# Four-layer conditioned sequence kernel: in layers 2 and 3 the attention output is read out for eight heads at once instead of four

## The chip, the cores and the metric

The kernel runs on one core of a Trainium2 chip, in one launch. The metric is device time in microseconds (us), and lower is better. Before the change three runs took 500.25, 498.73 and 500.51 us, with a median of 500.25 us.

Names used below: TensorE (PE) is the matmul engine, and PEld are its weight loads. VectorE is DVE, ScalarE is ACT, GpSimd is POOL, and SyncE (SP) issues the DMAs. Each engine works through its own instructions in the order in which the program gives them, and semaphores make one wait for another. PSUM is the memory that TensorE writes to, in eight banks of 128 partitions by 512 fp32 columns.

## The reference: what is computed

The input is four sequences of 256 tokens with 128 features, and a condition vector for each. Four layers follow one another; the code numbers them 0 to 3:

- layer 0: a transformer block with 16 heads of width 64, its norm shifted and scaled by the condition, then a GELU MLP;
- layer 1: a graph attention over the first 20 tokens;
- layer 2: attention with 16 heads of width 8 between two conditioned norms;
- layer 3: causal attention with 16 heads of width 8, then a GELU MLP.

The change concerns layers 2 and 3. Their attention is this:

```python
# layer 2, D = 128, 16 heads of width 8
energy = jnp.einsum('bhqd,bhkd->bhqk', q, k)
att = jax.nn.softmax(energy, axis=-1) / D ** 0.5
out = jnp.einsum('bhqk,bhkd->bhqd', att, v)
out = jnp.moveaxis(out, 1, 2).reshape(B, N, D) @ Wp.T + bp

# layer 3, causal, 16 heads of width 8
scores = jnp.where(causal, jnp.einsum('bhqd,bhkd->bhqk', q, k) * scale, -jnp.inf)
out = jnp.einsum('bhqk,bhkd->bhqd', jax.nn.softmax(scores, axis=-1), v)
x = x + gt_a * (out @ Wproj + bproj)
```

## The kernel before

The four sequences (b = 0 to 3) go through the layers one behind the other. There are twelve attentions, three layers by four sequences, and they form the heavy chain of work. Everything else is "light" work: norms, projections, MLPs, layer 1, and the making of queries and keys. The function `schedule` puts both into a list of ticks by fixed rules, and each engine's program is written by walking the same list. So the order of the instructions on every engine is fixed when the kernel is built. On TensorE a tick's heavy part comes first; on the other engines the light part does.

An attention takes 26 steps of two ticks. The next one may begin when this one has issued its 16 heads of scores, at step 16, so the end of one lies beside the beginning of the next. For layers 2 and 3 one step does the following for several heads at once, each at another stage:

1. TensorE computes the scores of head i, queries on the partitions (L1443 in layer 2, L1447 and L1449 in layer 3), into one of two score banks.
2. VectorE takes the negated maximum over the keys (L1121 in layer 2, L1118 in layer 3). Behind every fourth head it splits the four maxima into two bf16 parts (L1146, L1148, tile `m`).
3. TensorE transposes `m` (L1472), ScalarE copies the result (L909, `mT`), and GpSimd spreads it into the operand of the second scores (L714, tile `big`).
4. TensorE computes the scores again with keys on the partitions and the maxima already subtracted (L1489, L1491), and ScalarE takes the exponential of them into tile `pt` (L917).
5. Behind every fourth head TensorE multiplies `pt` by the values (L1538). A head has 32 partitions of the output bank: 8 rows of output, and rows of sums from ones that pad the values. Four heads fill the 128 partitions, 256 columns wide. Two banks take turns.

Then comes the read of that bank, here called the read-out, which the change is about. It consists of four operations, two of VectorE and two of ScalarE in turn:

- VectorE copies the row of sums of each head over its 32 partitions (L1154, a shuffle, `rden<-psum`),
- ScalarE takes the logarithm (L931) and then exp of its negative (L933), which is the reciprocal,
- VectorE multiplies the bank by it into tile `oT` (L1162, here called the product) and raises `o_done`.

One tick of another head's work lies between the shuffle and the product. An attention has four read-outs, at its steps 12, 16, 20 and 24, called first to fourth below. TensorE waits for `o_done` at two places: when it writes again to an output bank, and in the projection (L1609), where each chunk of four heads is one matmul of 256 columns against the padded output weights. `project` issues its chunks in three ticks: chunks 0 and 1, then 2, then 3. It begins at the earliest beside the last steps of the attention, so its last tick can stand right behind the fourth read-out's product.

The same queues carry light work. ScalarE writes `hL` (L877) and the first parts of queries and keys (L995); VectorE computes their remainders (L1326, `room`), behind which TensorE makes the values (L1728).

The functions that the diff touches, as they were:

## Time and profile before

| | |
|---|---|
| median of three runs | 500.25 us (498.73 to 500.51) |
| the profiled execution | 498.17 us |
| its span, first to last instruction | 496.4 us |
| TensorE busy | 410.4 us (83%) |
| VectorE busy | 310.9 us (63%) |
| ScalarE busy | 280.1 us (56%) |
| GpSimd busy | 175.7 us (35%) |
| mean granted TensorE clock | 0.965 of full speed |

All later numbers are from the one profiled execution, whose times are counted from the start of its span. Layers 2 and 3 take the time from about 277 us to 482 us, and what follows is the last sequence's MLP. The busy shares are means over stages with different limits. A timeline row gives start, duration, engine, line, what is written and read, and in brackets how long the engine had been idle before it and which instruction ended that.

### The profile page before, as it was taken

Reading aid. Unit: us, or ns where it says so; the run is one execution under the profiler, and the core shown is the slowest. Engines: PE = TensorE matmul, PEld = TensorE weight load, DVE = VectorE, ACT = ScalarE, POOL = GpSimd, SP = SyncE. Lnnn points to the kernel's source line nnn. Section 1 sums busy time; section 2 is a strip of 40 time slices with the busy share of each in tenths; the row PEclk is TensorE's granted clock in tenths of the full one; section 3 lists DMA queues with packets and bytes.
Section 4 is the critical chain, followed back from the end, with each engine's and each line's share of the span. In section 5 each row is a group of like instructions: output and inputs, shape, how many; then the busy total and the mean of one; then the engine's idle time right before and its main releaser. Section 6 shows DMA issues by size and latency. Waiting matters only on the chain. (4 is left out here: it accounts for less than half of the span.)

```text
span 496.4 us, 9353 instructions
## 1 busy us (share of the span) xinstructions
PE 410.4 (83%) x3196; PEld 261.3 (53%) x3196; DVE 310.9 (63%) x846; ACT 280.1 (56%) x596; POOL 175.7 (35%) x226
## 2 busy tenths in 40 slices
PE   4767788898889998889988788787688889799965
PEld 4534454555546555455545455445355666666644
DVE  4656776764573455726475766867688877675621
ACT  2333344375453846346755776456568566877754
POOL 7503211331263331774379222723133322321210
PEclk9999899999999999999997989879899999999997
DMA  6860033000000000120013030001222313210000
GB/s 160 303 61 2 9 30 48 1 1 1 0 1 2 1 1 12 45 73 2 0 33 85 13 101 27 3 1 41 87 75 87 96 34 98 82 59 12 3 12 11
DMA packets 34527, 21.25 MB, mean 43 GB/s; under 512 B 22832, under 2 KB 31408, under 8 KB 34096
## 3 DMA queue, kind: packets, MB, share of 16 engines
q1 hardware_dynamic: 34480, 20.65, 16.1%
q8 instruction: 26, 0.43, 0.4%
q14 instruction: 21, 0.17, 0.1%
HBM read 16.97 MB, written 3.67 MB: 42 GB/s over the span
## 5 line engine op out<-in xcount | busy, mean ns | idle before, releaser
L917 ACT ACTIVATE pt<-psum 128x512 f32<-128x512 f32 (+1 forms) x192 | 106.2, 558 | 95.5 <-PE psum L1514 47.2
L1121 DVE TENSOR_REDUCE negm<-psum 128x2 f32<-128x512 f32 x128 | 84.6, 683 | 38.5 <-PE psum L1443 24.7
L703 POOL TENSOR_TENSOR pairsum<-pt 128x256 f32<-128x256 f32 x64 | 46.8, 732 | 143.6 <-ACT pt L917 140.2
L714 POOL COPY big<-mT 32x1024 bf16<-32x1024 bf16 x32 | 33.2, 1038 | 119.4 <-ACT mT L909 119.0
L1489 PE MATMUL psum<-big 128*128 128x256 bf16 (+1 forms) x256 | 50.8, 268 | 4.8 <-POOL big L714 3.7
L1118 DVE TENSOR_REDUCE negm<-psum 128x3 f32<-128x384 f32 x64 | 34.8, 554 | 15.1 <-PE psum L1449 14.4
L1509 PE MATMUL psum<-big 64*128 64x256 f32 x256 | 40.1, 404 | 2.5 <-ACT pt L917 2.4
L1162 DVE TENSOR_TENSOR oT<-psum,rden 128x256 f32<-128x256 f32 x64 | 26.5, 415 | 18.8 <-ACT rden L933 18.2
L1538 PE MATMUL psum<-pt,room 128*64 128x256 f32 x256 | 35.6, 400 | 0.0
L1412 PE MATMUL psum<-hT,pt 128*128 128x256 f32 x128 | 33.3, 396 | 1.4 <-DVE negm L1121 1.3
L1538 PE MATMUL psum<-pt,vpad 128*32 128x256 f32 (+1 forms) x512 | 32.5, 373 | 1.6 <-DVE oT L1162 1.6
L1097 DVE COPY big<-psum 128x512 f32<-128x512 f32 x32 | 22.0, 688 | 18.0 <-PE psum L1412 17.7
L1041 DVE SCALAR_TENSOR_TENSOR xT<-psum,mods_all,xb 128x256 f32<-128x256 f32 x20 | 9.7, 483 | 37.1 <-PE psum L1609 18.7
L1489 PEld LDWEIGHTS psum<-big 128*128 128x128 bf16 x256 | 24.1, 100 | 14.3 <-ACT pt L917 5.4
L1443 PE MATMUL psum<-big 72*128 72x256 bf16 x128 | 26.3, 289 | 3.9 <-DMA big<-scratch 2.4
L789 POOL TENSOR_SCALAR xb<-xT,mods_all 128x256 f32<-128x256 f32 x24 | 22.3, 930 | 17.8 <-DVE xT L1041 16.5
L1447 PE MATMUL psum<-big 72*128 72x128 bf16 (+1 forms) x128 | 25.3, 249 | 3.5 <-DVE negm L1118 3.2
L1412 PEld LDWEIGHTS psum<-hT,pt 128*128 128x128 f32 x128 | 22.8, 192 | 9.7 <-issue 5.1
L1509 PEld LDWEIGHTS psum<-big 64*128 64x128 f32 x256 | 19.9, 190 | 13.1 <-ACT pt L917 5.8
L885 ACT CAST room<-big 128x512 bf16<-128x512 f32 x32 | 19.2, 613 | 11.9 <-DVE big L1097 11.8
L933 ACT ACTIVATE rden<-rden,zero 128x256 f32<-128x256 f32 x48 | 24.4, 509 | 1.6
L1449 PE MATMUL psum<-mask_qk,identb 128*128 128x128 bf16 x128 | 25.0, 220 | 0.0
(184 smaller groups left out, 858.9 us busy)
## 6 DMA issues: line engine op xcount, KB each, us to landing
big<-scratch SPq DMA_DIRECT2D x96, 96.0 KB
scratch<-room SPq DMA_DIRECT2D x48, 64.0 KB, 2.0
adj_s<-adj SPq DMA_DIRECT2D x16, 110.0 KB, 3.7
w0s<-w SPq DMA_DIRECT2D x1, 1536.0 KB, 8.3
w3s<-w SPq DMA_DIRECT2D x1, 1088.0 KB, 10.9
room<-wqk SPq DMA_DIRECT2D x2, 512.0 KB, 6.3
xT<-x_t SPq DMA_DIRECT2D x4, 128.0 KB, 2.2
w1s<-w SPq DMA_DIRECT2D x1, 512.0 KB, 8.9
```

The costliest lines, as they stand in the source:

```text
L703: nc.gpsimd.tensor_tensor(pairsum[:, u % SUM_RING, :], pt[:, pt_slot(u), 0:T], pt[:, pt_slot(u), T:2 * T], ALU.add).then_inc(pairsum_ready, 1)
L714: nc.gpsimd.tensor_copy(stacks[SHIFT_ROW:128, b % ROOMS, 0, GH * g:GH * (g + 1), :], mT[SHIFT_ROW:128, at % 2, :].unsqueeze(1).broadcast_t ...
L917: nc.scalar.activation(pt[:, pt_slot(u), 0:width], psum[:, ST_BANK + u % 2, 0:width], ACT.Exp, scale=EXP_SCALE[layer]).then_inc(pt_ready, 1)
L1118: ins = nc.vector.tensor_reduce(negm[:, g, :, j], bk[:, 0:384].rearrange("p (n k) -> p n k", n=NT + 1), AX_X, ALU.max, negate=True)
L1121: ins = nc.vector.tensor_reduce(negm[:, g, 0:NT, j], bk.rearrange("p (q k) -> p q k", q=NT), AX_X, ALU.max, negate=True)
L1162: nc.vector.tensor_tensor(oT[:, b % ROOMS, c, :], psum[:, O_BANK + o % 2, 0:T], rden[:, o % 2, :], ALU.mult).then_inc(o_done, 1)
L1412: ins = nc.tensor.matmul(s_bank("G", n, b)[:, s * T:(s + 1) * T], wqk0t[:, s, 128 * n:128 * (n + 1)], hT0[:, b % H_ROOMS], start=True, sto ...
L1443: ins = nc.tensor.matmul(bk[:, q * T:(q + 1) * T], lhs, keys, start=True, stop=True)
L1447: nc.tensor.matmul(bk[:, at:at + (q + 1) * 128], lhs, keys[:, 0:(q + 1) * 128], start=True, stop=False)
L1489: ins = nc.tensor.matmul(dst, lhs, rhs[:, q0:T], start=True, stop=(layer == 2))
L1509: nc.tensor.matmul(psum[:, ST_BANK + h % 2, k * T:(k + 1) * T], qk0[half, b % ROOMS, h // 2, 1, k * 128:(k + 1) * 128], qk0[half, b % ROOM ...
L1538: ins = nc.tensor.matmul(bk[at:at + m, qk:T], lhs, pt[:, pt_slot(u_base + h), k * T:(k + 1) * T - qk], start=(k == 0), stop=(k == NT - 1))
```

## The change

In layers 2 and 3 an output bank now takes eight heads before it is read: heads 0 to 3 (and 8 to 11) in columns 0 to 255 and heads 4 to 7 (12 to 15) in columns 256 to 511. There are two read-outs in an attention instead of four, at steps 16 and 24, each with the same four operations 512 columns wide. `HEADS_PER_CHUNK` keeps a projection chunk at four heads. The projection's ticks now hold chunk 0, chunk 1, and chunks 2 and 3 together. Layer 0 keeps its operations.

```diff
-HEADS_PER_O = {0: 2, 2: 4, 3: 4}
+HEADS_PER_O = {0: 2, 2: 8, 3: 8}
+HEADS_PER_CHUNK = {0: 2, 2: 4, 3: 4}
...
-PROJECT_CHUNKS = {0: [(0, 3), (3, 6), (6, 8)], 2: [(0, 2), (2, 3), (3, 4)], 3: [(0, 2), (2, 3), (3, 4)]}
+PROJECT_CHUNKS = {0: [(0, 3), (3, 6), (6, 8)], 2: [(0, 1), (1, 2), (2, 4)], 3: [(0, 1), (1, 2), (2, 4)]}
...
-        rden = sb("rden", [128, 2, T])
+        rden = sb("rden", [128, 2, 2 * T])
...
-                            nc.scalar.activation(rden[:, o % 2, :], sums, ACT.Ln).then_inc(lnsum_ready, 1)
+                            width = T if layer == 0 else 2 * T
+                            nc.scalar.activation(rden[:, o % 2, 0:width], sums, ACT.Ln).then_inc(lnsum_ready, 1)
                             act.wait_ge(lnsum_ready, o + 1)
-                            nc.scalar.activation(rden[:, o % 2, :], rden[:, o % 2, :], ACT.Exp, scale=-1.0,
+                            nc.scalar.activation(rden[:, o % 2, 0:width], rden[:, o % 2, 0:width], ACT.Exp, scale=-1.0,
                                                  bias=(lnd if layer == 2 else zero)[:, 0:1]).then_inc(rden_ready, 1)
...
-                            nc.vector.stream_shuffle(rden[:, o % 2, :], psum[:, O_BANK + o % 2, 0:T], [DH] * 32
+                            nc.vector.stream_shuffle(rden[:, o % 2, :], psum[:, O_BANK + o % 2, :], [DH] * 32
                                                      ).then_inc(sums_ready, 1)
...
-                            nc.vector.tensor_tensor(oT[:, b % ROOMS, c, :], psum[:, O_BANK + o % 2, 0:T],
-                                                    rden[:, o % 2, :], ALU.mult).then_inc(o_done, 1)
+                            n = HEADS_PER_O[layer] // HEADS_PER_CHUNK[layer]
+                            nc.vector.tensor_tensor(oT[:, b % ROOMS, n * c:n * (c + 1), :].rearrange("p c t -> p (c t)"),
+                                                    psum[:, O_BANK + o % 2, 0:n * T], rden[:, o % 2, 0:n * T], ALU.mult
+                                                    ).then_inc(o_done, 1)
...
-                        m = 128 // hpo
+                        m = 128 // hpc
...
-                                at = m * (h % hpo)
+                                at = m * (h % hpc)
...
-                                ins = nc.tensor.matmul(bk[at:at + m, qk:T], lhs,
+                                c0 = (h % hpo) // hpc * T
+                                ins = nc.tensor.matmul(bk[at:at + m, c0 + qk:c0 + T], lhs,
...
-                    chunks = H // HEADS_PER_O[layer]
+                    chunks = H // HEADS_PER_CHUNK[layer]
...
-                        pe.wait_ge(o_done, O_BASE[layer, b] + last)
+                        pe.wait_ge(o_done, O_BASE[layer, b] + (last * HEADS_PER_CHUNK[layer] - 1) // HEADS_PER_O[layer] + 1)
```

The list of ticks is the same. On VectorE, at the end of the third attention of layer 3, the read-outs stood behind the maxima of every fourth head:

```order
698 L1154 STREAM_SHUFFLE rden<-psum 128x256 [waits pt_used]
699 L1118 TENSOR_REDUCE negm<-psum 128x3 [waits s_full]
700 L1162 TENSOR_TENSOR oT<-psum,rden 128x256 [waits rden_ready]
701 L1118 TENSOR_REDUCE negm<-psum 128x3 [waits s_full] x2
702 L1135 TENSOR_TENSOR negm<-negm 128x4 [waits mT_full,max_done]
703 L1146 CAST m<-negm 128x2x4 [waits max_joined]
704 L1148 TENSOR_TENSOR m<-negm,m 128x2x4 [waits negm_hi]
705 L1118 TENSOR_REDUCE negm<-psum 128x3 [waits s_full]
706 L1154 STREAM_SHUFFLE rden<-psum 128x256 [waits pt_used]
707 L1118 TENSOR_REDUCE negm<-psum 128x3 [waits s_full]
708 L1162 TENSOR_TENSOR oT<-psum,rden 128x256 [waits rden_ready]
```

The same stretch of VectorE now, where the lines have moved by two or three (L1118 is L1120, L1154 is L1156, L1162 is L1165):

```order
663 L1120 TENSOR_REDUCE negm<-psum 128x3 [waits s_full] x4
664 L1137 TENSOR_TENSOR negm<-negm 128x4 [waits mT_full,max_done]
665 L1148 CAST m<-negm 128x2x4 [waits max_joined]
666 L1150 TENSOR_TENSOR m<-negm,m 128x2x4 [waits negm_hi]
667 L1120 TENSOR_REDUCE negm<-psum 128x3 [waits s_full]
668 L1156 STREAM_SHUFFLE rden<-psum 128x512 [waits pt_used]
669 L1120 TENSOR_REDUCE negm<-psum 128x3 [waits s_full]
670 L1165 TENSOR_TENSOR oT<-psum,rden 128x512 [waits rden_ready]
```

The third read-out is gone from between the maxima, and the fourth stands where it stood, twice as wide. On ScalarE the logarithms and exponentials go and widen in the same way.

On TensorE, at the projection of the same attention, before:

```order
1265 L1609 MATMUL psum<-oT,wproj3s 128x256 [waits o_done,pads_in,vpad_ready]
1266 L1609 MATMUL psum<-oT,wproj3s 128x256
1267 L1489 MATMUL psum<-big 128x256 [waits pt_ready]
1268 L1491 MATMUL psum<-mask_kq,identb 128x128
1269 L1489 MATMUL psum<-big 128x128
1270 L1491 MATMUL psum<-mask_kq,identb 128x128
1271 L1609 MATMUL psum<-oT,wproj3s 128x256 [waits o_done]
1272 L1447 MATMUL psum<-big 128x128 [waits mT_ready]
1273 L1449 MATMUL psum<-mask_qk,identb 128x128
1274 L1447 MATMUL psum<-big 128x256
1275 L1449 MATMUL psum<-mask_qk,identb 128x128
1276 L1609 MATMUL psum<-oT,wproj3s 128x256 [waits o_done]
```

And now (L1609 is L1614):

```order
1265 L1614 MATMUL psum<-oT,wproj3s 128x256 [waits o_done,pads_in,vpad_ready]
1266 L1493 MATMUL psum<-big 128x256 [waits pt_ready]
1267 L1495 MATMUL psum<-mask_kq,identb 128x128
1268 L1493 MATMUL psum<-big 128x128
1269 L1495 MATMUL psum<-mask_kq,identb 128x128
1270 L1614 MATMUL psum<-oT,wproj3s 128x256 [waits o_done]
1271 L1451 MATMUL psum<-big 128x128 [waits mT_ready]
1272 L1453 MATMUL psum<-mask_qk,identb 128x128
1273 L1451 MATMUL psum<-big 128x256
1274 L1453 MATMUL psum<-mask_qk,identb 128x128
1275 L1614 MATMUL psum<-oT,wproj3s 128x256 [waits o_done]
1276 L1614 MATMUL psum<-oT,wproj3s 128x256
```

One matmul has moved from ahead of the second scores to behind the last wait for `o_done`, which is now a wait for chunks 2 and 3 together.

## Rows read from the trace of the kernel before

**Rows 1.** Windows of the late attentions: busy us (instructions), granted clock, DMA share, GB/s
```profile
core 0: us, PE busy (x) PEld busy (x) DVE busy (x) ACT busy (x) POOL busy (x), PEclk, DMA share, GB/s
277.00:482.00 205.00, 169.52 (x1586) 112.06 (x1586) 144.80 (x435) 139.08 (x306) 60.00 (x62) 0.96 0.17 49
300.00:345.00 45.00, 35.95 (x275) 21.83 (x276) 32.02 (x89) 24.24 (x53) 16.57 (x21) 0.89 0.05 13
```

**Rows 2.** Groups by shape: count | busy us, mean ns of one | idle before, releasers
```profile
L917 ACT ACTIVATE pt<-psum 128x512 f32<-128x512 f32 x128 | 75.5, 594 | 84.5 <-PE psum L1514 47.2 <-PE psum L1549 26.8 <-PE psum L1489 9.7
...
L917 ACT ACTIVATE pt<-psum 128x384 f32<-128x384 f32 x64 | 30.8, 486 | 10.9 <-PE psum L1491 10.1
...
L931 ACT ACTIVATE rden<-rden 128x256 f32<-128x256 f32 x32 | 13.1, 410 | 2.5 <-DVE rden L1154 2.4
L933 ACT ACTIVATE rden<-rden,zero 128x256 f32<-128x256 f32 x48 | 24.4, 509 | 1.6
...
L1121 DVE TENSOR_REDUCE negm<-psum 128x2 f32<-128x512 f32 x128 | 84.6, 683 | 38.5 <-PE psum L1443 24.7 <-PE psum L1461 13.4
L1118 DVE TENSOR_REDUCE negm<-psum 128x3 f32<-128x384 f32 x64 | 34.8, 554 | 15.1 <-PE psum L1449 14.4
...
L1154 DVE STREAM_SHUFFLE rden<-psum 128x256 f32<-128x256 f32 x32 | 14.2, 443 | 0.0
L1162 DVE TENSOR_TENSOR oT<-psum,rden 128x256 f32<-128x256 f32 x64 | 26.5, 415 | 18.8 <-ACT rden L933 18.2 <-DVE bias L1243 0.4
```

**Rows 3.** Waits between 277 and 482 us: us in total, times, longest
```profile
DVE oT L1162 <- ACT rden L933: 11.9, 21, 1.4
...
PE psum L1472 <- DVE m L1148: 3.7, 6, 1.0
```

**Rows 4.** Timeline, last read of an attention of layer 3 and the projection behind it
```profile
459.54 0.45 DVE L1154 STREAM_SHUFFLE rden<-psum 128x256 f32<-128x256 f32 x1
...
460.08 0.41 ACT L931 ACTIVATE rden<-rden 128x256 f32<-128x256 f32 x1
...
460.52 0.51 ACT L933 ACTIVATE rden<-rden,zero 128x256 f32<-128x256 f32 x1
...
461.07 0.42 DVE L1162 TENSOR_TENSOR oT<-psum,rden 128x256 f32<-128x256 f32 x1 [0.34 <-ACT rden L933]
...
461.94 0.65 PE L1609 MATMUL psum<-oT,wproj3s 128*128 128x256 f32 x2
462.42 0.27 PE L1489 MATMUL psum<-big 128*128 128x256 bf16 x1
```

**Rows 5.** Timeline, two second reads whose product stands ahead of TensorE's next work
```profile
379.79 0.71 PE L1728 MATMUL psum<-w3s,hL 128*128 128x128 f32 x4 [1.13 <-DVE room L1326]
...
424.77 0.42 DVE L1162 TENSOR_TENSOR oT<-psum,rden 128x256 f32<-128x256 f32 x1 [1.14 <-ACT rden L933]
...
427.16 0.17 DVE L1148 TENSOR_TENSOR m<-negm,m 128x8 bf16<-128x8 f32 x1
...
427.47 0.27 PE L1472 MATMUL psum<-identb,m 128*128 128x128 bf16 x2 [0.58 <-DVE m L1148]
```

**Rows 6.** Timeline of TensorE behind two first reads
```profile
375.89 0.27 PE L1472 MATMUL psum<-identb,m 128*128 128x128 bf16 x2 [0.50 <-DVE m L1148]
...
396.30 0.41 PE L1386 MATMUL psum<-ident,xT 128*128 128x128 f32 x2 [0.76 <-DVE xT L1081]
```

**Rows 7.** Timeline, the last attention's third and fourth read
```profile
478.22 0.51 ACT L933 ACTIVATE rden<-rden,zero 128x256 f32<-128x256 f32 x1
478.63 0.47 ACT L917 ACTIVATE pt<-psum 128x384 f32<-128x384 f32 x1
...
479.25 0.86 PE L1538 MATMUL psum<-pt,vpad 128*32 128x256 f32 x16 [1.62 <-DVE oT L1162]
...
480.23 0.44 DVE L1154 STREAM_SHUFFLE rden<-psum 128x256 f32<-128x256 f32 x1
...
481.70 0.42 DVE L1162 TENSOR_TENSOR oT<-psum,rden 128x256 f32<-128x256 f32 x1 [1.02 <-ACT rden L933]
...
482.18 0.70 PE L1609 MATMUL psum<-oT,wproj3s 128*128 128x256 f32 x2 [0.58 <-DVE oT L1162]
```

More of the change, by code:

```diff
@@ L895, in attention @@
                 def attention(layer, b):
-                    width = NT * T if layer != 3 else T + 128
+                    pt_width = NT * T if layer != 3 else T + 128
                     for i in range(STEPS):
@@ L916, in attention @@
                                 act.wait_ge(g_full, H // 2 * B)
-                            nc.scalar.activation(pt[:, pt_slot(u), 0:width], psum[:, ST_BANK + u % 2, 0:width],
+                            nc.scalar.activation(pt[:, pt_slot(u), 0:pt_width], psum[:, ST_BANK + u % 2, 0:pt_width],
                                                  ACT.Exp, scale=EXP_SCALE[layer]).then_inc(pt_ready, 1)
@@ L1426, in attention @@
                 def attention(layer, b):
-                    hpo = HEADS_PER_O[layer]
+                    hpo, hpc = HEADS_PER_O[layer], HEADS_PER_CHUNK[layer]
                     if layer != 0:
@@ L1546, in values @@
                         for h in heads:
-                            at = m * (h % hpo)
+                            at = m * (h % hpc)
                             u = u_base + h
```

## The prediction, made before the run

> **What bounds the kernel now.** I read the windows of the stretch that the change touches first, then the durations by shape, the waits there, and last the timeline of all 32 read-outs. Between 277 and 482 us TensorE is busy for 169.5 of 205 us, VectorE for 144.8 and ScalarE for 139.1 [rows 1]. None is full, yet all orders are fixed, so the time is made by TensorE's 35 us of pauses and by what ends them. The read-out has a place in this. VectorE stood in front of the product, waiting for ScalarE's exponential, 21 times for 11.9 us [rows 3]; everything queued behind the product on VectorE, the next maxima and the tile `m`, is late with it. TensorE waits for `m` (3.7 us in six waits [rows 3]), for norms and for remainders that stand in the same queue. So I ask at each read-out whether it lies on TensorE's path, not how busy an engine is.
>
> **Durations of the wide operations.** None of the four was seen at 512 columns. ScalarE's exponential from PSUM takes 594 ns at 512 columns and 486 at 384, VectorE's maximum 683 and 554 [rows 2]: 0.84 and 1.01 ns a column. 256 more columns are thus 0.22 us on ScalarE and 0.26 on VectorE. From 410, 509, 443 and 415 ns [rows 2] I get 0.63 us for the logarithm, 0.72 for the exponential, 0.70 for the shuffle and 0.67 for the product. The other bound is twice the narrow one (0.82, 1.02, 0.89, 0.83), if nothing of a duration were fixed; I take the slopes, since both come from the same engines and type. Each wide read-out replaces two: ScalarE saves 2 x 0.92 - 1.35 = 0.49 us and VectorE 2 x 0.86 - 1.37 = 0.35. Over 16 wide read-outs that is 7.8 us of ScalarE and 5.6 us of VectorE taken off. But one read-out from shuffle to product becomes longer by 0.22 + 0.22 + 0.26 us, and by up to 0.26 more where the logarithm started right behind the shuffle: 0.7 to 0.95 us.
>
> **a. The projection behind the fourth read-out.** Before, near the end of layer 3's third attention, the shuffle starts at 459.54, the logarithm at 460.08, the exponential at 460.52, and the product ends at 461.49; the last chunk starts at 461.94, without a wait [rows 4]. Now the shuffle ends at 460.24, the logarithm runs from 460.29, the exponential from 460.94, the product from 461.69 to 462.36, and the wait for chunks 2 and 3 ends near 462.4. TensorE comes to it earlier than before, about 461.5, since one matmul of 0.48 us (461.94 to 462.42 [rows 4]) has moved behind the wait, and so it stands for 0.9 us. Then it has two matmuls: 462.4 + 0.96 = 463.4 instead of 462.42. That is +1.0 us, and nothing covers it, because TensorE runs on there without a pause. The pattern is found five times, at about 364, 387, 410, 437 and 460 us; at the first of them the old matmul started right with the product's end, so it costs 1.4. Sum +5.4 us. In layer 2's first two attentions light work separates the projection from the product, so nothing is added there.
>
> **b. Wide read-outs in front of something that TensorE waits for.** At the second read-out of layer 3's second attention the product had waited 1.14 us for ScalarE; behind it came the maxima, `m` at 427.16, and TensorE's transposes at 427.47 after 0.58 us of idling for `m` [rows 5]. The shuffle was early, so the chain grows by 0.7, and TensorE with it. At 379.79 the same stands before the values of the next attention: TensorE idled 1.13 us for the remainder L1326 [rows 5], queued behind the product. I count five such places, 0.4 to 0.7 us each, 3.1 us in all. At two more, ScalarE's wider pair alone delays a copy that TensorE waits for (`wT` near 323 us, `hL` near 401), 0.45 each. Sum +4.0 us. Other second read-outs fall into pauses with another cause, a DMA at 352 us among them, and count nothing.
>
> **c. The end.** ScalarE's exponential of the third read-out (478.22) stood just ahead of the last head's `pt` at 478.63, and TensorE's last group started at 479.25 [rows 7]. With that read-out gone the last `pt` comes earlier, less the 0.43 us that the wide second one puts in front of the same queue: the group starts 0.45 us sooner. Then the fourth chain, from 480.23 to 482.12 [rows 7], is serial: 0.26 + 0.22 + 0.22 + 0.26 = 0.95 us longer, and the projection has two matmuls behind it instead of one, 0.45 more. Sum +0.95 us, with nothing beside it.
>
> **d. What the removed read-outs give back.** First and third read-outs vanish: 0.7 us of VectorE's queue and 0.9 of ScalarE's, and the product's wait. TensorE gains only what it stood for. At 375.89 it idled 0.50 us for `m`, at 396.30 0.76 us for a norm's result behind the product [rows 6]. Site by site, capped by the pause: layer 2's first attention 1.5 us, second 1.15, third 0.6, fourth 0.9; layer 3's 1.3, 0.9, 0.4 and 0.3. Sum -7.0 us. In layer 3 the cap binds: near 459 us GpSimd's spread and the scores behind it come to the same time as `m` did, and of 0.76 us taken out of VectorE only 0.1 shortens the period.
>
> The moved matmul and the fewer waits for a free output bank cost nothing more: with two banks of eight heads the write of one waits for a read-out two earlier, which is long over. DMAs and GpSimd's program are unchanged.
>
> **Sum.** 5.4 + 4.0 + 0.95 - 7.0 = +3.3 us. The profiled execution took 498.17 us, its span 496.4 and 1.8 outside it, and would become 501.5. The median lies 2.1 us above the profiled execution; with that I forecast 503.5 us.
>
> The Trainium skill, Perfetto Trace Analysis, "Optimizing Scalar/DVE Operations", has rules for both sides. It says that larger operations improve throughput if the engine is saturated, by an overhead of about 125 ns for VectorE on PSUM and 93 for ScalarE on SBUF: an estimate by that is 32 x 0.125 + 32 x 0.093 = 7 us of engine time. And it says that where ScalarE and VectorE are not saturated but cause bubbles on others, smaller pieces may finish sooner. The busy times of rows 1, 71% and 68% of the window, speak for the second.
>
> **Rivals.**
>
> *Faster: the queues decide.* VectorE is packed without a gap in parts of layer 2 (about 367 to 376 us), and every 0.7 us taken out of it there comes back. If the narrow places of (d) give their full 0.7 rather than the capped value (16 x 0.7 = 11.2 us), and half of (a) is covered because everything ahead of the projection arrives earlier, the sum is 5.4/2 + 4.0 + 0.95 - 11.2 = -3.5 us: 496.7 us. For it: 21 of 32 products waited [rows 3], so the read-outs are on VectorE's path. Against it: TensorE's pauses behind first and third read-outs are mostly shorter than 0.7. It decides from the point where pauses behind removed read-outs add up to more than 10.4 us. Beside it stands the Trainium skill, VectorE: DVE Perf Modes, "The TRN2 errata", which advises tiles of 512 elements or more so that the fixed cost is paid once; by that rule alone the change is a gain.
>
> *No change: slack on both sides.* After a stall of (a) VectorE, ScalarE and GpSimd are ahead and later small pauses shrink by what was lost. Half of (a) and (b) is then returned: 2.7 + 2.0 + 0.95 - 7.0 = -1.3 us, 499 us, and if the gains are 6 rather than 7, 500 us. For it: TensorE has pauses of 0.3 us in every fourth head there. Against it: these pauses are waits on loops that start from TensorE itself, so they move with it.
>
> *Much slower: the clock.* Between 300 and 345 us, where TensorE pauses most, the granted clock was 0.89 [rows 1]: part of that stretch ran at the lower of its two levels (1.2 instead of 2.4 GHz). If the new stalls bring such a stretch in layer 3 too, a tenth of another 45 us is lost: +4.5 on top, 508 us. Against it: each stall is under 1 us.
>
> *The change doesn't do what it says:* if the wide shuffle or product cost twice the narrow one, VectorE saves nothing and each chain is 0.3 us longer: +3 us over the ten places of (a) and (b), 506.5 us.
>
> **From this to the numbers.** A measurement can tell about 0.5% (2.5 us) of this kernel from no change, so "same" is 497.75 to 502.75. My forecast case has 0.50, of which I put 0.38 above that bound and 0.12 below it, since 503.5 lies close to it; the clock and the doubled operations together 0.08, slower; no change 0.22, nearly all same; the queues 0.20, nearly all faster. That gives faster 0.21, same 0.33, slower 0.46. The range goes from 497.0 us, which takes in no change and the upper part of the fast case, to 507.0, which takes in the longer durations; the forecast case's own range is 501 to 506.
>
> **What would show it.** Shuffle and product near 0.70 and 0.67 us, logarithm and exponential near 0.63 and 0.72, sixteen each. At the five projections an idle time of TensorE of 0.6 to 1 us ended by the product, where there was none. Longer waits for `m` at second read-outs, shorter or none behind the places of the first and third. The last projection about 0.95 us later against the last group's start. VectorE's busy time 5.6 us lower and ScalarE's 7.8. I am wrong if TensorE's waits for VectorE's products stay under 2 us in sum, or if its pauses for `m` and norms shrink by more than 10 us.

## The result and the profile after

The changed kernel takes 504.09 us (median of 20 runs, 501.01 to 507.04), the kernel before 498.93 us (20 runs, 496.37 to 503.82). The ratio is 1.0086 with a 95% interval of 1.0063 to 1.0109: slower by 4.3 us (3.1 to 5.4). The plain difference of the two medians is 5.2 us; where this text says +4.3 us it goes by the ratio. The forecast was +3.3 us and slower, so the prediction was right in sign and somewhat low in size.

The profiled execution has a span of 500.5 us where it had 496.4. First the shapes, in the same columns as [rows 2]:

```profile
L1156 DVE STREAM_SHUFFLE rden<-psum 128x512 f32<-128x512 f32 x16 | 11.7, 730 | 0.0
L1165 DVE TENSOR_TENSOR oT<-psum,rden 128x512 f32<-128x512 f32 x16 | 11.0, 690 | 14.6 <-ACT rden L935 14.6
L933 ACT ACTIVATE rden<-rden 128x512 f32<-128x512 f32 x16 | 10.0, 625 | 3.1 <-DVE rden L1156 3.1
L935 ACT ACTIVATE rden<-rden,zero 128x512 f32<-128x512 f32 x8 | 5.8, 722 | 0.3
L935 ACT ACTIVATE rden<-rden,lnd 128x512 f32<-128x512 f32 x8 | 5.8, 722 | 0.3
```

Sixteen of each, at 0.73, 0.69, 0.63 and 0.72 us, where 0.70, 0.67, 0.63 and 0.72 were forecast. In these durations the merge saves engine time: 14.2 + 13.5 - 11.7 - 11.0 = 5.0 us on VectorE and 7.7 us on ScalarE (the 32 narrow products by themselves took 13.5 us; the 26.5 of [rows 2] are those of layer 0 too). The busy line of the changed kernel's page shows less (share of the span, instructions):

```profile
PE 408.8 (82%) x3196; PEld 260.5 (52%) x3196; DVE 308.4 (62%) x798; ACT 275.4 (55%) x564; POOL 175.7 (35%) x226
```

VectorE lost 2.5 us of busy time and ScalarE 4.7. The reason can be read where two instructions follow one another without a wait:

```profile
424.23 0.73 DVE L1156 STREAM_SHUFFLE rden<-psum 128x512 f32<-128x512 f32 x1
424.86 0.54 DVE L1120 TENSOR_REDUCE negm<-psum 128x3 f32<-128x384 f32 x1
...
427.17 0.69 DVE L1165 TENSOR_TENSOR oT<-psum,rden 128x512 f32<-128x512 f32 x1 [1.38 <-ACT rden L935]
427.78 0.55 DVE L1120 TENSOR_REDUCE negm<-psum 128x3 f32<-128x384 f32 x1
```

The next instruction starts 0.63 us behind the wide shuffle's start and 0.61 behind the wide product's, about 0.1 us before they end. Before, the same two pairs were 0.33 and 0.34 us apart, for durations of 0.44 and 0.42:

```profile
422.26 0.44 DVE L1154 STREAM_SHUFFLE rden<-psum 128x256 f32<-128x256 f32 x1
422.59 0.55 DVE L1118 TENSOR_REDUCE negm<-psum 128x3 f32<-128x384 f32 x1
...
425.11 0.55 DVE L1118 TENSOR_REDUCE negm<-psum 128x3 f32<-128x384 f32 x1
```

So for the queue a wide operation is worth 0.62 us and two narrow ones 0.67; for whoever waits for the result it is worth its whole duration. On ScalarE the exponential and its successor overlap by 0.09 us as well, at either width. Each instruction that is removed takes such an overlap with it, so the busy time falls by less than the sum of the durations: on ScalarE 32 instructions times 0.09 us are 2.9 us, and 7.7 - 4.7 = 3.0. The Trainium skill, Perfetto Trace Analysis, "Optimizing Scalar/DVE Operations", says of its per-instruction overheads (about 125 ns for VectorE on PSUM) that the profiled latency holds about twice as much, since the half that waits for the write's acknowledgement runs beside the next instruction. The rows agree: the overlap is 0.08 to 0.11 us, at 256 and at 512 columns alike.

The waits between 277 and 482 us, beside [rows 3]:

```profile
DVE oT L1165 <- ACT rden L935: 13.1, 13, 1.8
...
PE psum L1614 <- DVE oT L1165: 4.4, 5, 1.2
...
PE psum L1476 <- DVE m L1150: 3.3, 7, 0.9
```

The middle row is new. It stands for the five projections. The one that [rows 4] showed without a wait now reads:

```profile
462.99 0.73 DVE L1156 STREAM_SHUFFLE rden<-psum 128x512 f32<-128x512 f32 x1
...
463.76 0.63 ACT L933 ACTIVATE rden<-rden 128x512 f32<-128x512 f32 x1 [0.20 <-DVE rden L1156]
...
464.42 0.72 ACT L935 ACTIVATE rden<-rden,zero 128x512 f32<-128x512 f32 x1
...
465.17 0.69 DVE L1165 TENSOR_TENSOR oT<-psum,rden 128x512 f32<-128x512 f32 x1 [0.99 <-ACT rden L935]
...
465.92 1.13 PE L1614 MATMUL psum<-oT,wproj3s 128*128 128x256 f32 x4 [0.80 <-DVE oT L1165]
```

From the shuffle's start to the product's end there are now 2.87 us where there were 1.95, and TensorE stands 0.80 us for it. The second read-out and the first read-out's place, where [rows 5] and [rows 6] had 0.58 and 0.50 us:

```profile
430.14 0.27 PE L1476 MATMUL psum<-identb,m 128*128 128x128 bf16 x2 [0.94 <-DVE m L1150]
```
```profile
376.43 0.27 PE L1476 MATMUL psum<-identb,m 128*128 128x128 bf16 x2 [0.29 <-DVE m L1150]
```

And the end, beside [rows 7]:

```profile
482.65 0.86 PE L1543 MATMUL psum<-pt,vpad 128*32 128x256 f32 x16 [0.69 <-ACT pt L918]
...
486.58 1.13 PE L1614 MATMUL psum<-oT,wproj3s 128*128 128x256 f32 x4 [2.01 <-DVE oT L1165]
```

From the start of TensorE's last group to the end of the last projection there are 5.06 us where there were 3.63, by the start and the end of these instructions in the two traces.

**A table of drift.** ScalarE's copy `mT` comes at 32 places in every version, once for each four heads. Taking the start of each from the timeline of two executions, and subtracting, tells in which stretch a version falls behind. The table gives the change of that difference, us, from each `mT` to the next, in time of the kernel before; "chain, old" and "chain, new" are the last two experiments below, and "first wide, later" is the one with one wide read-out whose product stands a step later.

```
stretch (before)        what is there         after   chain,old  chain,new  first wide, later
387-393                 projection            +1.01    +0.58      +1.02      +0.01
393-398                 first read-out        -0.48     0.00       0.00      -0.48
398-404                 second                +0.43    -0.01       0.00      +0.42
404-410                 third                 -0.85    -0.01      -0.01      -0.01
410-416                 projection            +1.19    +0.60      +1.01      +0.01
416-423                 first                 -0.46    -0.01       0.00      -0.47
423-428                 second                +0.69     0.00       0.00      -0.36
428-436                 third                 -0.47     0.00       0.00      -0.01
436-443                 projection            +1.02    +0.59      +1.01       0.00
443-451                 first                 -0.46     0.00       0.00      -0.45
451-455                 second                +0.70     0.00       0.00      +0.23
455-459                 third                 -0.09    -0.01       0.00      +0.03
459-466                 projection            +0.96    +0.58      +0.99      -0.17
466-474                 first                 -0.42     0.00       0.00      -0.42
474 to the last group   third                 -0.51     0.00      -0.01      +0.42
last group to the last projection's end       +1.43    +0.97      +1.41       0.00
```

Before 371 us two executions also differ by the granted clock, and single stretches can't be put down to the change there. Twelve and fourteen us of before and of after:

```profile
320.00:332.00 12.00, 9.26 (x84) 5.41 (x81) 7.22 (x21) 7.13 (x15) 4.59 (x6) 0.72 0.01 1
348.00:362.00 14.00, 9.73 (x80) 5.14 (x72) 9.36 (x28) 8.09 (x19) 3.00 (x3) 0.88 0.25 75
```
```profile
320.00:332.00 12.00, 9.76 (x72) 5.55 (x73) 6.37 (x17) 6.55 (x13) 3.57 (x5) 0.57 0.01 2
348.00:362.00 14.00, 9.61 (x96) 5.31 (x93) 10.49 (x31) 8.64 (x19) 3.66 (x4) 1.00 0.30 81
```

The clock is the number behind the five busy times: 0.72 and 0.57 in the first stretch, 0.88 and 1.00 in the second. By the drift of `mT` the changed kernel lost 1.5 us between 321 and 330 us and won 1.7 between 349 and 360, which nearly cancels; how much of each the clock made isn't separated. From 371 to 484 us the clock was 1.00 in both.

### The profile page after: what moved, and what is told of

Same layout as the page of the kernel before. It is cut to its first block and busy times, and to the rows that moved or that the text cites. A ratio compares the mean times of both kernels' runs of the same rounds, so it can differ in the third digit from the quotient of the medians.

```text
span 500.5 us, 9257 instructions
## 1 busy us (share of the span) xinstructions
PE 408.8 (82%) x3196; PEld 260.5 (52%) x3196; DVE 308.4 (62%) x798; ACT 275.4 (55%) x564; POOL 175.7 (35%) x226
## 5 line engine op out<-in xcount | busy, mean ns | idle before, releaser
L1120 DVE TENSOR_REDUCE negm<-psum 128x3 f32<-128x384 f32 x64 | 35.3, 556 | 15.5 <-PE psum L1453 14.7
L1165 DVE TENSOR_TENSOR oT<-psum,rden 128x256 f32<-128x256 f32 (+1 forms) x48 | 24.1, 502 | 21.2 <-ACT rden L935 20.8
L886 ACT CAST room<-big 128x512 bf16<-128x512 f32 x32 | 19.1, 612 | 11.7 <-DVE big L1099 11.6
L1465 PE MATMUL psum<-room 64*128 64x256 bf16 x128 | 12.8, 276 | 13.3 <-DVE big L1099 7.7
## 6 DMA issues: line engine op xcount, KB each, us to landing
w3s<-w SPq DMA_DIRECT2D x1, 1088.0 KB, 10.4
```

The costliest lines, as they stand in the source:

```text
L1120: ins = nc.vector.tensor_reduce(negm[:, g, :, j], bk[:, 0:384].rearrange("p (n k) -> p n k", n=NT + 1), AX_X, ALU.max, negate=True)
```

## Experiments

Ratios are to the kernel before, run on the same chip in the same session, with 95% intervals; 1% is 5.0 us. Each kernel ran 12 times, those with the later projection and the last one 6 times.

**By layer.** The read-out's width is taken from a table of group sizes for each layer instead of one number; with [8, 8] in both layers the instructions are those of the changed kernel.

```diff
-HEADS_PER_O = {0: 2, 2: 8, 3: 8}
+O_GROUPS = {0: [2] * 8, 2: [8, 8], 3: [4] * 4}      # the second kernel: 2: [4] * 4, 3: [8, 8]
```

Layer 2 alone, expected: 

> Eight heads per output bank and the new projection ticks in layer 2 alone; layer 3 reads out every four heads as before. My theory is that the time is a sum of local delays on TensorE: read from the two traces, the point where layer 3's first attention is under way (TensorE's transposes at 398.00 us before, 399.24 after) stands +1.2 us later, of which layer 3's own first removed read-out had already given back about 0.9. So this kernel should be +2.1 us against before (ratio 1.004). The rival, slack on both sides, makes the two layers' delays cover each other: then this alone or layer 3 alone would show the whole +4.3 us and the other nothing.

Layer 3 alone, expected: 

> The same in layer 3 alone. By the sum of local delays +4.3 - 2.1 = +2.2 us against before (ratio 1.0045): three stalls at projections of 1 us, three second read-outs of 0.7 to 0.9, the end about 0.5 to 0.95, less 0.4 to 0.9 for each removed first or third read-out. By the rival 0 or +4.3.

Measured: 1.0028 [0.9991, 1.0065] for layer 2 alone, 1.0047 [1.0010, 1.0085] for layer 3 alone. That is +1.4 and +2.3 us, expected at +2.1 and +2.2, and their sum, 1.0075, is near the 1.0086 of both. The loss isn't in one layer, and neither layer by itself gains; the first interval takes in no change.

**By half.** The wide read-out for the first eight heads only, with the projection's old places, and for the last eight only, with the new ones.

```diff
+O_GROUPS = {0: [2] * 8, 2: [8, 4, 4], 3: [8, 4, 4]}  # the second kernel: [4, 4, 8]
```

First half, expected: 

> Heads 0 to 7 of each attention of layers 2 and 3 are read out together, heads 8 to 11 and 12 to 15 apart as before, and the projection's ticks are the old ones. The stalls at the projections and the longer end must be gone, with the gains of the removed third read-out; what stays is the wide second read-out (+5 to 6 us by the two traces) less the removed first one (-3.5). By my theory +2 us against before (ratio 1.004). If the stalls at the projections are the whole loss, as a rival has it, this is faster than before by the gains, about -3 us (0.994).

Second half, expected: 

> Heads 0 to 3 and 4 to 7 are read out apart as before, heads 8 to 15 together, with the new projection ticks. This keeps the five stalls at the projections (+5.4 us) and the longer end (+0.5 to 0.95), and the gains of the removed third read-out (-3 to -4). By my theory +2.5 us (ratio 1.005), and this and the kernel with the first half wide add up to the whole change, +4.3. If VectorE's queue is what counts and the projections' stalls are covered, it is -3 us.

Measured: 1.0016 [0.9981, 1.0052] and 1.0077 [1.0039, 1.0115]. The last eight heads, whose read-out the projection waits for, hold nearly the whole loss. The first half is not resolved from zero. Expected were 1.004 and 1.005, both inside the intervals, and the sum, 1.0093, is near the whole change again.

The drift decides between a sum of local delays and slack that covers them more sharply than these ratios. From 371 us on each of the four kernels shows, to 0.02 us, the changed kernel's steps where it has the same edit, and zero elsewhere. Layer 3 alone has +1.20 at its first projection (410-416) and -0.46 and +0.70 behind it, and 0.00 in all stretches before 393. Layer 2 alone is at 0.00 from 393 to 459. The first half wide has the steps of the first and second read-outs alone, the second half wide those of the third and of the projections. At the last group, where both halves have a share, they are +0.42 and -0.93, which is the -0.51 of the changed kernel. Two stretches differ. The first half wide loses 1.37 us at 376-382 instead of 0.69, where its granted clock was 0.57 (383 to 387 us in its own time). And layer 2 alone and the first half wide each win 0.13 us at 459-466.

**The moved matmul by itself.** The kernel before with the projection's new places.

```diff
-PROJECT_CHUNKS = {..., 2: [(0, 2), (2, 3), (3, 4)], 3: [(0, 2), (2, 3), (3, 4)]}
+PROJECT_CHUNKS = {..., 2: [(0, 1), (1, 2), (2, 4)], 3: [(0, 1), (1, 2), (2, 4)]}
```

Expected: 

> The kernel before with the projection's ticks of the change: chunk 0, chunk 1, chunks 2 and 3. Read-outs stay at four heads. In the trace of before TensorE reached the last chunk 0.3 to 0.5 us after the product had ended; it now reaches it 0.48 us earlier, so the wait is nearly nothing and the same matmuls are issued. I expect +0.2 us in the body and +0.45 at the end, where the moved matmul stands behind the wait with nothing beside it: +0.5 us (ratio 1.001). If the moved matmul were the larger part of the five stalls, as a rival has it, +3 us (1.006).

Measured: 1.0001 [0.9969, 1.0034]. Alone it costs nothing that the ratio can resolve. Its trace shows what was expected: +0.02, +0.19, +0.03 and +0.07 us at the last four projections and +0.43 at the end, 0.7 us in all.

**The projection one tick later.** If TensorE stands at the projection because the product is late, a tick more would give the product time. The same edit in the changed kernel and in the kernel before. It does more than that: the constant holds for every layer, so by the list of ticks the four projections of layer 0 move as well, those of layer 2's first two attentions stay where they are, and from layer 2's third projection on all norms, queries and keys come a tick later too.

```diff
-PROJECT_EARLY = 2
+PROJECT_EARLY = 1
```

In the changed kernel, expected: 

> The changed kernel with each projection one tick later (PROJECT_EARLY 1 instead of 2), so that one more head's scores stand between the wide product and chunks 2 and 3. If the stalls there are waits for the product's longer chain, they go, and with them about 4 us: +0.5 us against before (ratio 1.001), the end unchanged. If TensorE's time there is its own (the rival: the pause would turn up elsewhere, since the norm and the next queries and keys are a tick later too) it stays at +4 us.

In the kernel before, expected: 

> The control of the last one: the kernel before with each projection one tick later. There was no wait for the product at the projections, so nothing is to be had; the norms behind the projections come a tick later. 0 to +1 us (ratio 1.000 to 1.002). If a later projection is a gain by itself, this shows it, and the gain of the changed kernel is not the stall's.

Measured: 1.0200 [1.0137, 1.0263] and 1.0148 [1.0097, 1.0200]. Both expectations failed, and as a test of the stall the pair doesn't count for much, since more than half of the loss in the two profiles is not at the places it was made for: by the `mT` at 276 us, ahead of layers 2 and 3, the kernel before had lost 3.9 us of its 7.1 by the edit, and the changed one 3.8 of its 6.0. In the stretch from 213 to 226 us alone it was 2.9 and 1.3. At layers 2 and 3 the pause at the first five projections did shrink, from 4.4 to 2.7 us in sum, but others grew in its place; TensorE's waits between 277 and 487 us in the changed kernel with the edit:

```profile
PE psum L1733 <- DVE room L1330: 8.1, 6, 2.3
PE psum L1493 <- POOL big L715: 7.3, 10, 1.4
PE psum L1476 <- DVE m L1150: 4.6, 8, 1.0
...
PE psum L1614 <- DVE oT L1165: 2.7, 5, 0.6
```

Without it the first three were 6.7, 5.1 and 3.3. In the kernel before, which never stood at these projections, the edit alone raised the waits for `big` from 3.7 to 7.1 us. Behind the later projection TensorE pauses longer for the maxima and for `big`:

```profile
395.38 1.13 PE L1614 MATMUL psum<-oT,wp2s 128*128 128x256 f32 x4 [0.53 <-DVE oT L1165]
...
399.48 0.23 PE L1451 MATMUL psum<-big 72*128 72x128 bf16 x1 [0.57 <-DVE negm L1120]
...
401.27 0.27 PE L1493 MATMUL psum<-big 128*128 128x256 bf16 x1 [0.78 <-POOL big L715]
```

In the changed kernel without the edit the two last pauses are 0.26 and 0.34 us (at 395.38 and 396.96). Why the earlier layers lose, and how the rest divides, the runs don't show.

**The product later.** VectorE waits in front of the product of the second read-out, and the next group's maxima are behind it. Here the product stands one step later, behind two maxima.

```diff
-                        o = o_at(layer, i - 1)
+                        o = o_at(layer, i - 1) if layer == 0 or i == STEPS - 1 else o_at(layer, i - 2)
```

Expected: 

> The changed kernel with the product of the second (first wide) read-out one step later on VectorE, so that the chain shuffle, logarithm, exponential has one more head's work beside it. The product of the fourth read-out stays where it is. If the cost at second read-outs is VectorE standing in front of the product (0.6 to 1.4 us of idling each in the trace of after), most of it goes: -3 to -4 us against the changed kernel, ratio 1.001 against before. If the cost is ScalarE's 1.35 us block in front of the exponentials and copies, it stays: 1.008.

Measured: 1.0070 [1.0036, 1.0105]. The expected recovery didn't come: against 1.0086 the gain is too small to resolve. In the drift, the second read-outs near 425 and 453 did turn from +0.69 and +0.70 to -0.37 and +0.22, but the one near 380 stayed at +0.75 and the one near 401 at +0.43, and the projections stayed at +1.0 to +1.2. The one near 380 shows that moving the product is no cure there. These are rows of the next kernel, whose product is moved too:

```profile
378.97 0.88 DVE L1346 SCALAR_TENSOR_TENSOR room<-psum,zero,room 128x256 f32<-128x256 f32 x2 [0.50 <-ACT room L1007]
379.76 0.68 DVE L1181 TENSOR_TENSOR oT<-psum,rden 128x512 f32<-128x512 f32 x1
...
379.90 0.71 PE L1750 MATMUL psum<-w3s,hL 128*128 128x128 f32 x4 [1.52 <-DVE room L1346]
...
382.46 0.27 PE L1492 MATMUL psum<-identb,m 128*128 128x128 bf16 x2 [0.24 <-DVE m L1160]
```

The remainder no longer stands behind the product, but now it waits 0.50 us for its first part on ScalarE, which stands behind the wide logarithm and exponential. And the product now stands in front of `m`, for which TensorE pauses again. Of the 0.76 us that this kernel loses there, 0.36 had come by the start of the values (L1750).

**One wide read-out, product later.** What the pieces above leave as the best version: the first eight heads wide, that product a step later, the last eight heads and the projection as before; in both layers, and in layer 3 alone.

```diff
                         o = o_at(layer, i - 1)
+                        if o is not None and O_GROUPS[layer][o] == 8 and i < STEPS - 1:
+                            o = None
+                        late = o_at(layer, i - 2)
+                        if late is not None and O_GROUPS[layer][late] == 8:
+                            o = late
```

In both layers, expected: 

> In layers 2 and 3 the first eight heads end in one read-out of 512 columns (step 16), the last eight in two of 256 as before, the projection's matmuls at their old places; and the product of the wide read-out stands one step later on VectorE than in the changed kernel. The half change without the moved product gave 1.0016 [0.998, 1.005]. My theory (a wide second read-out costs about 0.7 us because TensorE waits for the shift m of the next group behind the product; with the product a step later that is about zero or a gain of 0.4, as the kernel with both products later showed at 423 and 451): 499 to 501 us beside a before of about 499.5, ratio 1.000 to 1.001, and the pause for m of the group at the second read-outs falls from 0.9 to under 0.5 us. Rival (it was not VectorE's order but the longer chain itself, or ScalarE's block, that costs there): the ratio stays at 1.002 to 1.003.

In layer 3 alone, expected: 

> Layer 2 as before the change; in layer 3 alone the first eight heads end in one read-out of 512 columns, its product a step later, the last eight heads in two of 256 and the projection at its old places. My theory: four attentions that gain the dropped first read-out (0.4 to 0.5 us each in the drift of the changed kernel) and lose nothing at the second: 1 to 2 us faster than before, ratio 0.997 (0.995 to 0.999). Rival: the drop of the first read-out only moves a wait, ratio 1.000 to 1.001; a gain under 0.5% may not be told from none.

Measured: 0.9984 [0.9948, 1.0019] and 0.9986 [0.9952, 1.0021]. The first came out below the time expected, the second as expected, and neither can be told from the kernel before. The last column of the table shows the mechanism in the first of them: each dropped first read-out gives 0.42 to 0.48 us, and the wide second ones in the table cost 0.42, -0.36 and 0.23, not 0.43, 0.69 and 0.70 (the one near 380, ahead of the table, costs 0.76); TensorE's pause for `m` near 427 us, 0.94 in the changed kernel, is gone. In the last attention the wide pair on ScalarE takes 0.42 back before the last group starts. From 371 us on that is 0.9 us won in the profile, 0.2%, less than these runs resolve.

**The chain by itself.** The kernel before, with four read-outs; only the four operations of the fourth run on 512 columns. The second 256 columns are leftovers in the bank and of no use. The first kernel has the projection's old places, the second the new ones.

```diff
+def wide_at(layer, i):
+    return 2 * T if layer != 0 and o_at(layer, i) == 3 else T
...
-                            nc.scalar.activation(rden[:, o % 2, :], sums, ACT.Ln)
+                            nc.scalar.activation(rden[:, o % 2, 0:wide], sums, ACT.Ln)
```

The exponential, shuffle and product are widened in the same way.

Old places, expected: 

> The kernel before with one thing changed: in layers 2 and 3 the four operations of the fourth read-out (shuffle, logarithm, exponential, product) run on 512 columns instead of 256; the second half of each is of no use and is used by nothing. Number of operations, banks and the places of the projection's matmuls stay. Each chain is longer by 0.29+0.21+0.22+0.26 = 0.98 us by the durations of the changed kernel. My theory (the projection has about 0.5 us of slack before the change, and then each us of chain is a us of TensorE): about +0.5 us at four projections, +0.9 at the first, +0.95 at the end: +3 to +5 us, ratio 1.006 to 1.010. Rival (the loss is in the two matmuls that the changed kernel must issue after the product, not in the chain): +1 us, from the end alone, ratio 1.002. Second rival (the durations count twice, on ScalarE's and VectorE's order as well): +8 us, 1.016.

New places, expected: 

> As the kernel with the fourth chain at 512 columns, and in addition the projection's matmuls at the places of the changed kernel (1, 1, 2 instead of 2, 1, 1), which by themselves cost nothing (ratio 1.0001). My theory: the two costs are not a sum, since with the second pair of heads on the last place nothing stands on TensorE between its last other work and the wait: the stall is about the whole 1.0 us (first 1.4): +5 to +7 us, ratio 1.010 to 1.014, and TensorE's waits at the projection for oT are 1.0 to 1.3 us each. Rival (the place of the matmul is nothing in either case): as the kernel with the old places, within 0.2%.

Measured: 1.0104 [1.0073, 1.0135] and 1.0133 [1.0078, 1.0188], the first at the upper end of what was expected. The profiles are sharper than the ratios. The projection near 465 us with the old places, and with the new:

```profile
463.72 1.08 PE L1617 MATMUL psum<-oT,wproj3s 128*128 128x256 f32 x4
464.92 0.65 PE L1617 MATMUL psum<-oT,wproj3s 128*128 128x256 f32 x2
466.22 0.70 PE L1617 MATMUL psum<-oT,wproj3s 128*128 128x256 f32 x2 [0.37 <-DVE oT L1169]
```
```profile
464.80 0.65 PE L1617 MATMUL psum<-oT,wproj3s 128*128 128x256 f32 x2
465.56 0.65 PE L1617 MATMUL psum<-oT,wproj3s 128*128 128x256 f32 x2
467.29 1.13 PE L1617 MATMUL psum<-oT,wproj3s 128*128 128x256 f32 x4 [0.79 <-DVE oT L1169]
```

In the table the first loses 0.58 to 0.60 us at each projection and nothing anywhere else, and 0.97 at the end; the second 0.99 to 1.02 and 1.41. At the first projection (360-366), ahead of the table, it is 0.97 and 1.41. Summed over all five and the end that is 4.3 and 6.8 us, or 0.9% and 1.4%, near the two ratios. So at four places the longer chain (+0.98 us) costs 0.6, because 0.4 us of slack lay behind the old place; and the moved matmul, which alone costs 0.02 to 0.19 us there, takes this slack away. At the end there was no slack: chain and matmul cost 0.97 and 0.43 by themselves, and 1.41 together. The rival that put the loss on the matmuls, not the chain, is out (it gave 1.002 for the first kernel), and so is the one that let the durations count twice (1.016).

## Why the prediction was right, point by point

- *Durations.* Right to 0.03 us (the shuffle 0.73, forecast 0.70). The doubled durations of the fourth rival are out.
- *a, five projections, +5.4 us.* Right. Measured +1.0, +1.2, +1.0 and +1.0 at the last four; at the first (360 to 366 us) the pause is 1.23 us and the drift +1.6, and in the chain kernel with the new places +1.4. In sum 5.8. The two chain kernels show both halves of the argument, the chain and the matmul behind the wait.
- *b, wide read-outs in front of TensorE's needs, +4.0 us.* The size is right where it can be read: +0.69 near 380 (376 to 382 us), +0.43 near 401, +0.69 near 425 and +0.70 near 453, forecast at 0.4 to 0.7. The mechanism is shown near 425 and 453, where moving the product takes the loss away or most of it. The `hL` place near 401 keeps its 0.42 when the product moves, as a delay by ScalarE must. Near 380 it is only half right: the prediction saw the remainder behind the product alone, but ScalarE's wider pair holds it too, for about half of the loss, and the moved product delays `m` by the rest. The `wT` place near 323 can't be judged: the clock there was 0.57 against 0.72.
- *c, the end, +0.95 us.* Measured -0.51 until the last group and +1.43 behind it, +0.92 in sum; forecast -0.45 and +1.40. Up to the last projection's end the two profiles differ by 4.8 us; the span grew by only 4.1, mostly since the last MLP matmuls took 1.89 us instead of 2.62 in that execution (the granted clock was 0.99 beside 0.73).
- *d, what is given back, -7.0 us.* From 371 us on -3.8 to the last `mT`, where the shares of layer 2's last attention and of layer 3 had been forecast at 3.8. By attention it is 0.55, 1.33, 0.93, 0.55 and 0.42, forecast 0.9, 1.3, 0.9, 0.4 and 0.3. The share before that isn't readable. The cap was right: near 457 us a whole read-out less on both engines gave 0.09 us.
- *Busy times.* Wrong: VectorE fell by 2.5 us, not 5.6, and ScalarE by 4.7, not 7.8. The step that failed took the fall of the durations (5.0 and 7.7 us measured) for the fall of the busy time. It left the sum nearly alone, since most terms are pauses and chains, where the whole duration counts, and since (d) took 0.7 us of VectorE's queue for a removed pair, which is near the 0.67 measured.
- *The total.* Part of its closeness is luck. The forecast of 503.5 us stood on a median of three runs, 500.25; over 20 runs the kernel before has 498.93. That is 1.3 us less, so that 503.5 met 504.09 with an increase that was too small by 1.0 us by the ratio, and by 1.9 by the medians.
- *Rivals.* "The queues decide" needed more than 10.4 us back; from 371 us on the dropped read-outs give 0.1 to 0.85 each and 3.8 in sum. "Slack on both sides" expected half of a stall to come back; in the two chain kernels nothing comes back in 100 us (0.00 and -0.01 in eleven stretches). The clock: in the changed kernel it stayed at 1.00 in layer 3. It did fall in two other profiles, to 0.57 at 383 to 387 us in the first half wide and at 407 to 411 us in the kernel before with the later projection. The first of these began within 2 us behind a pause of 1.85 us; the changed kernel has the same pause, 1.86 us, and its clock stayed, so the pause alone doesn't explain it.

What stays open: the total of +4.3 us is 1 us above the forecast. The forecast lies in the measured interval, and the measured time in my range. From 371 us to the last projection's end the traces differ by 3.8 us, and my terms for that part give 2.8 to 3.7. What lies before 371 us, most of layer 2, may hold the rest: up to there the traces differ by +1.0 us, but the clock differs too, and layer 2 alone measured +1.4 us with an interval of -0.5 to +3.3. The runs don't settle that.

## What to carry to other kernels

Merging two dependent read-outs saves the engines' queues little (0.05 us a pair on VectorE here) and makes the chain from the first operation to the last longer by nearly the full difference of the durations (2.87 us instead of 1.95 in the rows of the projection). So look at what waits for the last link before widening it, and widen only those groups whose result nobody stands for; here even that gave no gain that the runs resolve. An edit that costs almost nothing by itself, like a matmul moved behind a wait, may do so only because of slack that the next edit uses up.

## What the runs showed of the hardware that was not expected

- Profiled durations overlap their successor by about 0.1 us on VectorE for operations that read PSUM (0.44 us long, 0.33 apart; 0.69 long, 0.61 apart), and by 0.09 us on ScalarE for the exponential (0.51 long, 0.42 apart; 0.72 long, 0.63 apart). Removing such an instruction frees its queue by the smaller number.
- A loss on TensorE is kept to the hundredth where the order of the instructions is the same: the 0.58 us that the first chain kernel adds at 387-393 is still there at the last group (479 us), although TensorE has pauses in every group on the way. Where the order is another, some can come back: in the kernel before with the later projection the drift turned by -1.2 us at 404-410 and by -1.3 at 416-423.
- Near 320 to 332 us the same stretch was granted a clock of 0.57, 0.72 or 0.86 in the profiles of the changed kernel, of the kernel before and of the one with layer 2 alone. In the first two profiles the drift over this stretch is 1.5 us, which is why medians over many runs and drift behind 371 us were used.
